# The fourth turn of two cross-attention loops written out, without the steps for batches past the last

## What was changed

In both stages the loops of all engines run three turns, and the fourth follows as straight code, made by the same Python function with `final=True`. There the steps ahead for a batch past the last (n >= 8 of the turn), the query steps for tiles past the last and the context and query loads for them are left out. A step left out is remembered (`left_out`), and the next step of that engine adds it to its count (`one`). Waits of other engines for steps left out are left out too. Shown are the counting, SyncE and TensorE of layer 0, and TensorE of layer 1; the other engines are changed in the same way, and every step's `then_inc(sem, 1)` becomes `then_inc(sem, steps.one())`:

```diff
@@ -35,7 +35,7 @@
         self.names = [n.removesuffix("'") for n in names.split()]
         self.ahead = {n.removesuffix("'") for n in names.split() if n.endswith("'")}
         self.per_turn = len(self.names)
-        self.counted = 0
+        self.counted = self.left = 0
         assert len(set(self.names)) == self.per_turn, names
 
     def skip_to(self, eng, name, steps):
@@ -51,6 +51,14 @@
         eng.wait_ge(self.sem, self.counted)
         if self.counted < self.per_turn:
             eng.sem_inc(self.sem, self.per_turn - self.counted)
+
+    def left_out(self, steps):
+
+        self.left += steps
+
+    def one(self):
+        steps, self.left = 1 + self.left, 0
+        return steps
 
     def first_turn(self, eng):
         eng.sem_inc(self.sem, self.per_turn)
...
@@ -520,17 +528,22 @@
                 sp.wait_ge(pro["vlast_out"], 1)
                 sp.dma_start(c.dram["vlast0"], VL[:, :]).then_inc(vl_stored, 16)
                 sp.wait_ge(vl_stored, 16)
-                with sp.Fori(0, NT // 2) as i:
+                def turn(i, final):
                     for u in range(2):
                         sp.wait_ge(pe.sem, of_tile(pe, "lk", u - 2, i))
                         load_last(u, i)
                         for j in range(TB):
                             n = u * TB + j
-                            sp.wait_ge(pe.sem, of(pe, "v", n, i))
-                            load_context(n + TB, i)
-                        sp.wait_ge(pe.sem, of(pe, "s", u * TB + 3, i))
-                        load_queries(u + 2, i)
-                sp.wait_ge(qt_in[1], 16 * (NT // 2 + 1))
+                            if not final or n + TB < N:
+                                sp.wait_ge(pe.sem, of(pe, "v", n, i))
+                                load_context(n + TB, i)
+                        if not final:
+                            sp.wait_ge(pe.sem, of(pe, "s", u * TB + 3, i))
+                            load_queries(u + 2, i)
+
+                with sp.Fori(0, NT // 2 - 1) as i:
+                    turn(i, False)
+                turn(NT // 2 - 1, True)
                 rest = False
                 for name in c.loads:
                     if rest:
...
                     te.wait_ge(c.loaded[name], 16)
-                with te.Fori(0, NT // 2) as i:
+                def turn(i, final):
+                    def ahead(step, n):
+                        if final and n >= N:
+                            pe.left_out(1)
+                        else:
+                            step(n, i)
+
                     for n in range(N):
                         u, last = n // TB, n % TB == TB - 1
                         transposes(n, i)
                         if n % TB == 0:
                             te.wait_ge(dve.sem, of_tile(dve, "res", u - 1, i))
-                        values(n + 3, i)
+                        ahead(values, n + 3)
                         weighted(n, i)
                         if last:
                             last_probs_T(u, i)
-                        keys(n + 4, i)
+                        ahead(keys, n + 4)
                         if last:
                             last_keys(u, i)
-                        scores(n + 3, i)
+                        ahead(scores, n + 3)
                         if last:
-                            output(n, u, i)
+                            if not final or n + 4 < N:
+                                te.wait_ge(act.sem, of(act, "kT", n + 4, i))
+                            output(u, i)
+
+                with te.Fori(0, NT // 2 - 1) as i:
+                    turn(i, False)
+                turn(NT // 2 - 1, True)
 
             @block.scalar
             def _(sc):
...
@@ -1787,28 +1846,46 @@
                 pe.skip_to(te, "xT2", 1)
                 context_T(2, 0)
                 pe.skip_to_end(te)
-                with te.Fori(0, NT // 2) as i:
+                def turn(i, final):
+                    def ahead(step, n):
+                        if final and n >= N:
+                            pe.left_out(1)
+                        else:
+                            step(n, i)
+
+                    def other_tiles(n):
+                        return final and queries_step(n)[0] >= 2
+
                     for n in range(N):
                         u, last = n // TB, n % TB == TB - 1
                         probs_T(n, i)
-                        te.wait_ge(act.sem, act.after(queries_name((n - 1) % N)[0].removesuffix("'"),
-                                                      i + (queries_step((n - 1) % N)[0] >= 2) - (n == 0)))
-                        key_square(n + 2, i)
+                        if n == 0 or not other_tiles(n - 1):
+                            te.wait_ge(act.sem, act.after(queries_name((n - 1) % N)[0].removesuffix("'"),
+                                                          i + (queries_step((n - 1) % N)[0] >= 2) - (n == 0)))
+                        ahead(key_square, n + 2)
                         if last:
                             last_probs_T()
                         mixed_context(n, i)
                         if last:
                             te.wait_ge(dve.sem, of_tile(dve, "pL", u, i))
-                        key_scale(n + 2, i)
+                        ahead(key_scale, n + 2)
                         tile, step = queries_step(n)
-                        heads_queries(tile, step, i)
-                        scores(n + 2, i)
+                        if other_tiles(n):
+                            pe.left_out(1)
+                        else:
+                            heads_queries(tile, step, i)
+                        ahead(scores, n + 2)
                         if last:
                             values(u, i)
-                        context_T(n + 3, i)
+                        ahead(context_T, n + 3)
                         if last:
-                            te.wait_ge(act.sem, of_tile(act, "QT", tile, i, f"_{step}"))
+                            if not other_tiles(n):
+                                te.wait_ge(act.sem, of_tile(act, "QT", tile, i, f"_{step}"))
                             output(u, i)
+
+                with te.Fori(0, NT // 2 - 1) as i:
+                    turn(i, False)
+                turn(NT // 2 - 1, True)
 
             @block.scalar
             def _(sc):
```

More of the change, by code:

```diff
@@ L864, in _, with turn, ahead @@
                 ve.wait_ge(pro["rstd"], 3)
-                with ve.Fori(0, NT // 2) as i:
+                def turn(i, final):
+                    def ahead(step, n, steps=1):
+                        if final and n >= N:
+                            dve.left_out(steps)
+                        else:
+                            step(n, i)
                     for n in range(N):
@@ L878, in _ @@
                             xt = c.X[:, bass.ds(2 * i + u, 1), :].rearrange("p t d -> p (t d)")
-                            nc.vector.tensor_tensor(xt, xt, B[0][:, 0:D], ALU.add).then_inc(dve.sem, 1)
+                            nc.vector.tensor_tensor(xt, xt, B[0][:, 0:D], ALU.add).then_inc(dve.sem, dve.one())
+                with ve.Fori(0, NT // 2 - 1) as i:
+                    turn(i, False)
+                turn(NT // 2 - 1, True)
 def stage_l0_gla(c):
@@ L1643, in _, with turn, ahead @@
                 nc.gpsimd.tensor_tensor(c.X[:, :, :], c.X[:, :, :], bc(c.rep("L1_xattn_bo"), 1, NT), ALU.add).then_inc(ready, 1)
-                with gp.Fori(0, NT // 2) as i:
+                def turn(i, final):
+                    def ahead(step, n, steps, of_turn=N):
+                        if final and n >= of_turn:
+                            pool.left_out(steps)
+                        else:
+                            step(n, i)
                     for n in range(N):
                         if n % TB == 2:
[L1647 to L1650, removed]
+                            ahead(last_keys, n // TB + 1, 1, 2)
+                        ahead(key_root, n + 2, 2)
+                        ahead(context_root, n + 3, 2)
+                        ahead(last_probs, n + 1, 1)
+                with gp.Fori(0, NT // 2 - 1) as i:
+                    turn(i, False)
+                turn(NT // 2 - 1, True)
             @block.tensor
@@ L1856, in _, with turn, ahead @@
                 act.skip_to_end(sc)
-                with sc.Fori(0, NT // 2) as i:
+                def turn(i, final):
+                    def ahead(step, n, steps=1):
+                        if final and n >= N:
+                            act.left_out(steps)
+                        else:
+                            step(n, i)
                     for n in range(N):
-                        context_out(n + 2, i)
+                        ahead(context_out, n + 2)
                         sc.wait_ge(pe.sem, of(pe, "pT", n, i))
-                        nc.scalar.copy(probsT[:, 1, :], B[7][:, 0:384]).then_inc(act.sem, 1)
-                        exps(n + 1, i)
```

(17 more changed lines are left out.)

148 lines of the change are left out of this document (76 added, 72 removed).

## The computation

```python
q, k, v = x[b] @ Wq + bq, ctx[b] @ Wk + bk, ctx[b] @ Wv + bv   # layer 0; layer 1: no biases, layer norms around Wq and Wk
p = softmax(q[h] @ k[h].T * scale)
x[b] += concat_over_heads(p @ v[h]) @ Wo + bo
```

## Where the time went without the edit

| | us |
|---|---|
| median of 3 runs (1361.67 to 1363.83) | 1362.37 |
| the profiled execution, its own time | 1360.56 |
| its span in the profile | 1358.5 |
| TensorE matmul busy (8226 instructions) | 1114.7 (82%) |
| TensorE weight load busy | 799.5 (59%) |
| VectorE busy (1618 instructions) | 620.4 (46%) |
| ScalarE busy (1068 instructions) | 408.3 (30%) |
| GpSimd busy (325 instructions) | 239.0 (18%) |
| mean granted TensorE clock | 0.899 |
| one batch of the first loop | 6.15 |
| one batch of the second loop, not a tile's last | 9.6 |
| row maximum, one exponential, normalization of the first loop, means | 1.225, 0.482, 1.372 |
| last matmul of the first loop ends | 310.5 |
| last VectorE operation of the second loop ends | 1005.3 |

### One profiled run, no edit

The page is one execution under the profiler, slowest core; times in us unless marked ns, Lnnn a source line. Parts: engine busy times, 40 slices in busy tenths (PEclk is TensorE's granted clock), DMA queues, the critical chain, the costliest instruction groups (busy, mean ns, idle before and its releaser), DMA issues. The chain is left out here.

```text
span 1358.5 us, 23038 instructions
## 1 busy us (share of the span) xinstructions
PE 1114.7 (82%) x8226; PEld 799.5 (59%) x8226; DVE 620.4 (46%) x1618; ACT 408.3 (30%) x1068; POOL 239.0 (18%) x325
## 2 busy tenths in 40 slices
PE   5989999998467965767999999999956745998997
PEld 3557767774444652445777777767745633554665
DVE  3257666665342134425564555555545523223232
ACT  0045545553123200124343344334412212112221
POOL 5991000001213001103121111111101033000000
PEclk9899999998678978868999999999986756997999
DMA  7011111143000000021011101100132000000001
GB/s 203 16 53 49 47 39 55 47 139 93 0 0 0 0 1 3 0 78 43 1 48 48 47 0 47 47 29 19 47 86 74 3 1 2 1 0 1 0 0 32
DMA packets 51797, 47.62 MB, mean 35 GB/s; under 512 B 13896, under 2 KB 44272, under 8 KB 51472
## 3 DMA queue, kind: packets, MB, share of 16 engines
q1 hardware_dynamic: 47522, 46.67, 11.6%
q10 hardware_dynamic: 4208, 0.12, 0.2%
HBM read 37.90 MB, written 2.33 MB: 30 GB/s over the span
## 5 line engine op out<-in xcount | busy, mean ns | idle before, releaser
L1693 PE MATMUL banks<-l_kvT,l_QT 128*128 128x257 f32 x408 | 98.6, 391 | 0.0
L1717 PE MATMUL banks<-l_probsT,l_xh 128*128 128x384 f32 x256 | 89.8, 495 | 5.3 <-DVE l_probsT L1973 5.3
L1693 PEld LDWEIGHTS banks<-l_kvT,l_QT 128*128 128x128 f32 x408 | 75.3, 191 | 13.9 <-issue 0.2
L1911 DVE CUSTOM_DVE_ANT_0 l_sco<-banks,l_rkB 128x257 f32<-128x257 f32 x102 | 38.3, 422 | 92.0 <-PE banks L1693 92.0
L596 PE MATMUL banks<-l_ctxT,L_xattn_Wk_sb 128*128 128x256 f32 x288 | 72.2, 393 | 7.6 <-DVE l_v L821 5.7
L604 PE MATMUL banks<-L_xattn_Wv_sb,l_ctxT 128*128 128x256 f32 x280 | 67.1, 382 | 2.1 <-ACTq L47 1.9
L1717 PEld LDWEIGHTS banks<-l_probsT,l_xh 128*128 128x128 f32 x256 | 46.9, 193 | 32.2 <-issue 7.3
L596 PEld LDWEIGHTS banks<-l_ctxT,L_xattn_Wk_sb 128*128 128x128 f32 x288 | 52.1, 191 | 20.6 <-DVE l_v L821 10.1
L737 ACT ACTIVATE l_probs<-banks,l_nmax 128x257 f32<-128x257 f32 x136 | 62.9, 482 | 2.5 <-DVE l_nmax L817 2.5
L2582 PE MATMUL banks<-mo_xnT,moe_W_sb 128*128 128x512 f32 x128 | 59.7, 613 | 2.2 <-DVE mo_xnT L2652 2.2
L2664 DVE SCALAR_TENSOR_TENSOR x_sb<-banks,mo_G,x_sb 128x512 f32 x32 | 22.5, 746 | 80.9 <-PE banks L2604 80.9
(11 more groups left out here) (443 smaller groups left out, 2214.3 us busy)
## 6 DMA issues: line engine op xcount, KB each, us to landing
l_ctxT<-in_ctxT SPq DMA_DIRECT2D x36, 257.0 KB, 2.7
l_ck<-in_ctx SPq DMA_DIRECT2D x36, 256.0 KB, 3.6
moe_W_sb<-in_moe_W SPq DMA_DIRECT2D x2, 2048.0 KB, 14.4
l_qTt<-l_qT SPq DMA_DIRECT2D x10, 384.0 KB, 3.6
l_qt<-l_space SPq DMA_DIRECT2D x10, 256.0 KB, 2.4
L_attn_w_sb<-in_L_attn_w SPq DMA_DIRECT2D x3, 768.0 KB, 6.4
x_sb<-in_x SPq DMA_DIRECT2D x1, 1024.0 KB, 7.9
W<-in_cols SPq DMA_DIRECT2D x1, 1024.0 KB, 12.1
```

The source lines that it names most:

```text
L1693: mm = nc.tensor.matmul(B[3 + g][:, 0:KEYS], QT[u % 2][:, k, j, 4 * g:4 * g + 4, :].rearrange("p h q -> p (h q)"), kvT[:, j, k, :], start= ...
L1717: mm = nc.tensor.matmul(B[6 + m][:, 0:384], xh[:, n % TB, h, m * XW:m * XW + P], probsT[:, h, :], start=(h == 0), stop=(h == 1))
```

## Timing with the edit

Faster: a run takes 1.5% less time than it did.

The changed kernel takes 1342.86 us (median of 4 runs, 1340.72 to 1344.60), the kernel before 1363.02 us (4 runs, 1361.67 to 1363.83). The ratio is 0.9852 with a 95% interval of 0.9835 to 0.9870: 20 us less, 18 to 22 by the interval. The profiled execution took 1343.58 us.

A forecast was written before the change was run, and what follows sets the result against it. The prediction took TensorE to bound both loops. First stage 10 us and second 12 sum to 22, less 3 for the clock: 1362.4 - 19 is 1343 us, 8 times in 10 between 1337 and 1352.

The forecast's parts named there:

- the term for the second stage: Second cross-attention stage, last turn: leaving out query steps and steps for batches past the last gives together 12 us.
- that for the first stage: First cross-attention stage: dropping four keys, three values and three scores (15.7 us) brings the end about 10 us earlier.
- the term for the clock: Both tails: an estimated 3 us taken off the gain, as TensorE will be half idle there.
- TensorE bounds both loops: Both stages' loops: TensorE sets the pace; in the first its steps fill nearly the whole 6.15 us batch.
- the query steps in the four batches: Second stage, last turn: four batches lose only the query step, 0.94 us each and 3.8 together.
- the last two batches: Second stage, last turn: about 6.4 us of a 9.6 us batch goes, but about 8.3 us gained for both.
- the 1.90 us wait and the 4.54 us group: Trace before: idle of 1.90 us ahead of a mixed-context group of 4.54 us (2.75 elsewhere), cited for the clock.
- the last transposes: First stage's tail: last softmax and VectorE's order hold them to some 6.5 us behind the last scores.
- The rival, code run once stalls the engines: Written-out turns: fetching new code stalls some 3 us per batch over 16 batches, 48 us, giving 1388 us; slower 0.05.

## Looking back

### Why the prediction was right

The forecast was 1343 us, the kernel takes 1342.86. The mechanism was right; the term for the second stage was close, that for the first stage too large, one gain and one small cost were not foreseen, and the term for the clock hides that.

The main cause of the gain: steps for batches past the last stood in TensorE's queue ahead of the last batches' own work, and leaving them out brings the end of each stage forward. With the fourth turn written out but nothing left out, the kernel takes 1356.68 us against 1361.84 of the kernel before beside it; with the steps left out as well, 1342.86 against 1363.02. The loads for those batches have no part in it that can be measured: with nearly all of them put back the kernel takes 1340.85 us.

- **TensorE bounds both loops.** Right for the second, where it was tested. With the six query steps of the second loop's last turn put back alone, the last turn grew by 4.5 us, 4.4 of it in the four batches that still prepare others. These steps also have a part on ScalarE, which came back with them. In the first loop no single kind of step was put back; there the traces alone say it, with waits of only 0.20 us in a batch of 6.15.
- **The second stage gives 12 us.** The part for the steps left out was right: the last turn, from its first transposes to the end of its output matmul, fell from 94.94 to 79.46 us, and 3.3 of these 15.5 us are there with the turn only written out (91.67 us), so the steps are worth 12.2. The parts too: the query steps in the four batches 4.4 us (3.8 forecast), the last two batches 7.4 us and 0.4 for the context transposes ahead of them (8.3 forecast for both batches).
- **Not foreseen: the end of the loop.** The prediction took the 1.90 us wait and the 4.54 us group at the head of the second loop's fourth turn only as a sign of what idle does to the clock. It did not ask what VectorE was doing: VectorE sat idle for 2.85 us with the transposes ready, at its own jump back to the loop's head, and with the fourth turn as straight code that idle is 0.13 us. The gain is 3.3 us against the profile of the kernel before, whose clock dipped at this place; against a third turn without a dip (92.99 us) it is 1.3. It is there in the second stage only: in the first, VectorE shows no such idle at its jump back.
- **The first stage gives 10 us.** Too much: from the fourth turn's first transposes to the next stage's first matmul there were 56.84 us before, and 48.3 in the executions of this code whose clock held longest, so 8.5. The term that was mis-sized is this tail, by 1.5 us. The rows place most of it: the last transposes came 6.8 us behind the last scores instead of 6.5, a batch of written-out code that still prepares others took 6.22 instead of 6.15 us, three times, and the output matmul took 1.74 instead of 1.12 us, as the clock fell in the middle of it.
- **The clock takes 3 us off.** In the profiled execution it took 2.9 in the first stage: granted clock 0.88 over its fourth turn, 51.19 us instead of 48.30, with the last eight transposes at 1.97 instead of 1.09 us, behind waits of 1.59 and 1.84 us. With 22 matmuls put into the waits of that tail the granted clock was 1.00 to its end and 0.50 later, in the next stage, and the kernel took 1342.16 us; that is one execution. By the Trainium skill (TensorE: Matmul & The Clock Gate, "What's actually happening") the engine's clock follows how busy it has been recently; that execution fits it. But it is no fixed price: two of five profiles with this tail show 48.3 to 48.4 us and three 50.1 to 51.2 (one of these with the added matmuls), and in the second tail it cost nothing in three executions and 1.6 to 1.7 us in two.
- **The sum.** Forecast 10 + 12 - 3 = 19. By the traces 5.7 to 8.5 in the first stage, 13.8 to 15.5 in the second, 19.5 to 24 in all; measured 20 (18 to 22). That the forecast fell within a microsecond is in part luck: 1.5 us too much for the first tail and a clock term that does not always apply, against 1.3 to 3.3 us at the loop's end that it did not know of.
- **The rival, code run once stalls the engines:** 48 us of stalls were not there. With the turns written out and nothing left out, each batch that is not a tile's last took 0.06 to 0.07 us longer than in the loop, some 0.5 us a stage (57.36 us against 56.84 in the first), which the prediction put at nothing. In the second stage the gap saved at the loop's head outweighs it.

### What to carry to other kernels

In a software pipeline the steps ahead of the last turn are not free: in the second loop here, where TensorE bounds the loop and does them, each query step of 0.94 us cost 1.1 us until the drain became a chain of evictions and softmax, and from there on next to nothing. Price the two parts apart: by busy time up to the last useful step ahead, by the dependent chain behind it. At a loop's head look at every engine for idle time that nothing explains; where the engine that bounds the loop waits for it, one written-out turn saves it once (here 1.3 us, and 2.0 more where the clock had dipped), and it comes back at every turn that still jumps.

### What the runs showed of the hardware that was not expected

VectorE's jump back to the head of the second loop shows as 2.56 to 2.95 us without work, at all 18 such jumps in the eight profiles, though the operation behind it was ready; with the code running on, 0.13 us. TensorE waited 1.6 to 2.0 us for it each time, and in two of the 18 its clock then fell (4.54 and 4.16 us for a group of 2.84 elsewhere behind such a wait). At the first loop's jump VectorE shows no gap. ScalarE shows none at the second loop's, but it had been idle for 2.70 us before, which would hide one: its eviction starts 0.03 us after the transposes' last modelled end.

The clock of one and the same tail differs from execution to execution, by 2.9 us of 50, and the stretch from the first loop's end to the second loop's start, which no kernel here changed, by 9 us between profiles (296.5 to 305.6 us from the values matmul of the linear attention to the second loop's first transposes). One profile each is too little for comparing spans; the stretches around the change, with their clock beside them, were steadier.

The first turn of the second loop, which no kernel here changed, takes 90.7 us in four profiles, where the granted clock is 1.00 over its first 5 us, 92.0 to 92.1 in three, where it is 0.71 to 0.73, and 93.6 in one, where it is 0.50.
